# Windowed attention with group norm and a dynamic convolution: scores four groups ahead, and v computed into two halves of the partitions

**Profile.** One profiled execution on the slowest core, in us unless ns is written; L12 is line 12 of the kernel. 1 busy time (PEld: TensorE's weight loads), 2 busy tenths in 40 slices (PEclk: granted clock), 3 DMA queues, 4 the chain that ended last, 5 costly groups with the idle time before them and its releaser, 6 DMA issues.

```text
span 1663.7 us, 49474 instructions
## 1 busy us (share of the span) xinstructions
PE 1512.5 (91%) x19768; PEld 1063.3 (64%) x19768; DVE 1310.6 (79%) x2409; ACT 1080.2 (65%) x1750; POOL 1025.1 (62%) x838
## 2 busy tenths in 40 slices
PE   0799999989999999998979999999999999999896
PEld 0376767665657777765556767677556777777555
DVE  4599999865579999996457999998547888888644
ACT  0477777753657787873456777776256787787424
POOL 1278888870058888883016888888103898888500
PEclk9999999999999999999989999999899999999999
DMA  9122222235442222333551233222435111111165
GB/s 229 27 67 69 58 63 58 59 84 111 112 130 65 59 58 62 89 77 71 108 172 40 60 75 89 63 61 68 90 92 171 41 40 39 39 39 29 44 136 177
DMA packets 94574, 134.03 MB, mean 81 GB/s; under 512 B 18200, under 2 KB 67576, under 8 KB 93560
## 3 DMA queue, kind: packets, MB, share of 16 engines
q1 hardware_dynamic: 82536, 100.11, 23.7%
q10 hardware_dynamic: 11920, 32.36, 8.6%
HBM read 78.02 MB, written 27.70 MB: 64 GB/s over the span
## 4 chain that ended last, share of the span: by engine, by line
PE 53%; DVE 13%; POOL 11%; issue 10%; SPq 4%; DMA 4%; ACT 3%; POOLq 0%; ACTq 0%; DVEq 0%
PE ps_t L936 7%; PE ps_s L923 6%; PE ps_t L965 5%; PE ps_o L949 5%; POOL area L337 5%; PE ps_qk L906 5%; DVE area L701 4%; PE ps_s L1028 4%; PE ps_vy L958 4%; PE ps_vy L959 4%; PE ps_vy L912 3%; PE ps_qk L902 3%; DVE sm L710 3%; POOL area L351 2%; PE ps_o L1028 2%
## 5 line engine op out<-in xcount | busy, mean ns | idle before, releaser
L337 POOL TENSOR_TENSOR area<-area,mx 128x768 f32<-128x768 f32 x256 | 376.7, 1472 | 248.4 <-DVE mx L706 248.2
L342 POOL TENSOR_TENSOR area<-area,rc 128x768 f32<-128x768 f32 x256 | 376.4, 1471 | 52.1 <-DVE rc L714 52.0
L436 ACT ACTIVATE area<-area 128x768 f32<-128x768 f32 x256 | 215.8, 843 | 188.8 <-POOL area L337 187.7
L701 DVE TENSOR_TENSOR area<-ps_s,bias 128x768 f32<-128x768 f32 x256 | 244.9, 956 | 93.4 <-PE ps_s L923 87.5
L706 DVE TENSOR_REDUCE mx<-area 128x12 f32<-128x768 f32 x256 | 244.0, 953 | 8.9
L710 DVE TENSOR_REDUCE sm<-area 128x12 f32<-128x768 f32 x256 | 242.5, 947 | 3.9
L440 ACT ACTIVATE area<-ps_t 128x768 f32<-128x768 f32 x256 | 203.3, 794 | 45.8 <-PE ps_t L936 45.7
L936 PE MATMUL ps_t<-idn,area 128*128 128x128 f32 x1536 | 222.8, 281 | 0.8
L949 PEld LDWEIGHTS ps_o<-area,v 128*32 128x32 f32 x6144 | 124.7, 110 | 131.8 <-ACT area L440 97.6
L958 PEld LDWEIGHTS ps_vy<-wp,area 96*128 96x128 f32 x1024 | 160.8, 191 | 72.5 <-issue 58.3
L958 PE MATMUL ps_vy<-wp,area 96*128 96x96 f32 x1024 | 198.1, 275 | 5.5 <-ACT area L447 3.1
(11 more groups left out here) (135 smaller groups left out, 2144.5 us busy)
## 6 DMA issues: line engine op xcount, KB each, us to landing
x<-x ACTq DMA_DIRECT2D x64, 408.0 KB, 7.4
out<-x SPq DMA_DIRECT2D x60, 384.0 KB, 4.9
area<-toep SPq DMA_DIRECT2D x176, 128.0 KB, 3.4
slab<-in_x SPq DMA_DIRECT2D x32, 576.0 KB, 4.6
chunk<-in_x SPq DMA_DIRECT2D x96, 192.0 KB, 4.7
slab<-in_x SPq DMA_DIRECT2D x32, 192.0 KB, 4.9
x<-in_x SPq DMA_DIRECT2D x4, 768.0 KB, 18.1
x<-in_x ACTq DMA_DIRECT2D x4, 768.0 KB, 19.0
```

Source lines behind the costliest of these rows:

```text
L337: nc.gpsimd.tensor_tensor(s[i % 4], s[i % 4], mx[i % 4][:].unsqueeze(2).broadcast_to([P, GH, N]), ALU.subtract).then_inc(s_sub, 1)
L342: nc.gpsimd.tensor_tensor(s[i % 4], s[i % 4], rc[i % 4][:].unsqueeze(2).broadcast_to([P, GH, N]), ALU.mult).then_inc(s_p, 1)
L436: nc.scalar.activation(s[i % 4], s[i % 4], ACT.Exp).then_inc(s_exp, 1)
L701: tt(s[i % 4].rearrange("p (e j a) k -> p e j (a k)", e=2, a=2), ps_s[:, :, 0:2 * P].rearrange("p j (e n) -> p e j n", e=2), term, ALU.add ...
```

**Timings so far.**

| what | value |
|---|---|
| time, median of 3 runs | 1667.78 us (1663.07 to 1667.91) |
| time of the profiled execution | 1665.52 us, span 1663.7 us |
| TensorE matmul busy | 1512.5 us, 91% |
| TensorE weight load busy (overlaps) | 1063.3 us, 64% |
| VectorE busy | 1310.6 us, 79% |
| ScalarE busy | 1080.2 us, 65% |
| GpSimd busy | 1025.1 us, 62% |
| mean granted TensorE clock | 0.98 |

**Reference program.**

```python
x = x + window_attention(group_norm(x))   # 8x8 windows, shifted by 4; 6 heads of 16 channels
x = x + dynamic_depthwise_conv(group_norm(x))   # 7x7 taps per sample and channel

# window_attention, for every window of 64 tokens
q, k, v = split(xw @ qkv_w.T + qkv_b)
attn = softmax(q * 16**-0.5 @ k.T + bias[head] + mask)
out = (attn @ v) @ proj_w.T + proj_b
```

**Modification.** Scores are computed four slots ahead (`AHEAD` 4), still in four buffers; in a slot TensorE issues them behind keys and projection, or behind v and queries, and VectorE adds their bias at the end of its slot. GpSimd and ScalarE keep their distances (3 and 2 slots). ScalarE copies the transposed probabilities ahead of the exponential. v was computed two windows at a time with all 128 columns of a padded weight, and VectorE copied it out in four pieces a unit, each a window's half of the partitions and a parity of heads. Now every window has two products, one for even and one for odd heads, which go to the lower and the upper half of the partitions; ScalarE copies them out in two pieces a unit. The columns of the v weight are loaded in that order.

```diff
-AHEAD = 3
+AHEAD = 4
+VH = PAIRS * HD
 # tensor
             def val(ua, k):
                 wait_past(pe, s_y, ua - 1)
-                for p in range(UP):
-                    last = mm(ps_vy[:, P * p:P * (p + 1)], xn[k][:, P * p:P * (p + 1)], wqkv[:, 2 * C:],
-                              start=True, stop=True)
+                for wi in range(UW):
+                    for a in range(2):
+                        last = mm(ps_vy[N * a:N * (a + 1), VH * wi:VH * (wi + 1)], xn[k][:, N * wi:N * (wi + 1)],
+                                  wqkv[:, 2 * C + VH * a:2 * C + VH * (a + 1)], start=True, stop=True)
                 last.then_inc(s_vmm, 1)
                         transpose(i, n, DENSE if (first and k < 2) or (last and k >= 2) else 0)
-                        if not (last and i + AHEAD >= 2 * KU):
-                            pe.wait_ge(s_add, n + AHEAD)
-                            u = (h + AHEAD) // 2
-                            scores((h + AHEAD) % 2, n + AHEAD, ua + u, (k + u) % 2)
                         # h == 0: keys, project; h == 1: val, queries
+                        if not (last and i + AHEAD >= 2 * KU):
+                            pe.wait_ge(s_add, n + AHEAD)
+                            u = (h + AHEAD) // 2
+                            scores((h + AHEAD) % 2, n + AHEAD, ua + u, (k + u) % 2)
                         attend(h, n, ua, k % 2)
 # scalar
+            def evac_v(ua, i):
+                act.wait_ge(s_vmm, ua + 1)
+                for a in range(2):
+                    src = ps_vy[N * a:N * (a + 1), 0:UW * VH].rearrange("k (w d) -> k w d", d=HD)
+                    dst = v[i][N * a:N * (a + 1), :, :].rearrange("k w (j a d) -> k (w j) a d", a=2, d=HD)
+                    last = nc.scalar.activation(dst[:, :, a, :], src, ACT.Copy)
+                last.then_inc(s_v, 1)
-                        if not (last and i + AHEAD - 1 >= 2 * KU):
-                            exp(i + AHEAD - 1, n + AHEAD - 1)
                         evac_pt(n)
+                        more = not (last and i + 3 >= 2 * KU)
                         if h == 0:
                             if not (last and k >= 2):
                                 evac_k(ua + 2, k % 2)
+                            if more:
+                                exp(i + 3, n + 3)
                             # normalise
                         else:
+                            if not (last and k == KU - 1):
+                                evac_v(ua + 1, (k + 1) % 2)
                             # square, copy_rows
+                            if more:
+                                exp(i + 3, n + 3)
                             if not (last and k >= 1):
                                 evac_q(ua + 3, (k + 1) % 2)
 # vector
-            def evac_v(ua, i, w):
-                dve.wait_ge(s_vmm, ua + 1)
-                for par in range(2):
-                    src = ps_vy[N * w:N * (w + 1), :].rearrange("k (p j a d) -> k p j a d", p=UP, a=2, d=HD)
-                    dst = v[i][N * par:N * (par + 1), :, :].rearrange("k (p w) (j a d) -> k p w j a d", w=2, a=2, d=HD)
-                    last = nc.vector.tensor_copy(dst[:, :, w, :, par, :], src[:, :, 0:PAIRS, par, :])
-                last.then_inc(s_v, 1)
                         left = 2 * KU - 1 - i if last else AHEAD
-                        if left >= AHEAD:
-                            ahead = i + AHEAD
-                            add_bias(ahead, n + AHEAD, edge, int(bottom))
-                            row_max(ahead, n + AHEAD)
-                        if h == 1 and not (last and k == KU - 1):
-                            evac_v(ua + 1, (k + 1) % 2, 0)
-                        if left >= AHEAD - 1:
-                            row_sum(i + AHEAD - 1, n + AHEAD - 1)
-                            invert(i + AHEAD - 1, n + AHEAD - 1)
-                        if h == 1 and not (last and k == KU - 1):
-                            evac_v(ua + 1, (k + 1) % 2, 1)
+                        if left >= 2:
+                            row_sum(i + 2, n + 2)
+                            invert(i + 2, n + 2)
                         # h == 0: statistics of a chunk, evac_y
+                        if left >= AHEAD:
+                            ahead = i + AHEAD
+                            add_bias(ahead, n + AHEAD, edge, int(bottom))
+                            row_max(ahead, n + AHEAD)
```

More of the change, by code:

```diff
@@ L95, in conv_preact_kernel @@
         rc = [sb(f"rc{i}", [P, GH]) for i in range(4)]
-        wqkv = sb("wqkv", [C, 2 * C + P])
+        wqkv = sb("wqkv", [C, 3 * C])
         wp = sb("wp", [C, C])
@@ L206, in wait_past @@
                 eng.wait_ge(counter, count)
-        CONST_DMAS = 17
+        CONST_DMAS = 19
         def row_of(r):
@@ L326, in _ @@
         def _(pool):
-            nc.gpsimd.memset(wqkv[:, 3 * C:], 0.0)
             nc.gpsimd.memset(ones[:], 1.0).then_inc(s_cleared, 1)
@@ L363, in row @@
                         left = 2 * KU - 1 - i if last else AHEAD
-                        if left >= AHEAD:
-                            sub_max(i + AHEAD, n + AHEAD)
-                        if left >= AHEAD - 1:
-                            mult(i + AHEAD - 1, n + AHEAD - 1)
+                        if left >= 3:
+                            sub_max(i + 3, n + 3)
+                        if left >= 2:
+                            mult(i + 2, n + 2)
                         if h == 1 and not (first and k == 0):
@@ L379, in sample @@
                     pool.wait_ge(s_cleared, 3)
-                for i in range(AHEAD):
+                for i in range(3):
                     sub_max(i, WG * b + i)
-                for i in range(AHEAD - 1):
-                    mult(i, WG * b + i)
+                    if i > 0:
+                        mult(i - 1, WG * b + i - 1)
                 row(b, 0, True, False)
@@ L554, in sample @@
                             evac_q(UNITS * (b + 1) + i, i)
+                        if g == 11:
+                            evac_v(UNITS * (b + 1), 0)
                         if g in (13, 19):
@@ L582, in _ @@
             const(gm_w[:], gmat)
-            const(wqkv[:, 0:3 * C], qkv_wT)
+            const(wqkv[:, 0:2 * C], qkv_wT[:, 0:2 * C])
+            for a in range(2):
+                wv = qkv_wT[:, 2 * C:].rearrange("c (j a d) -> c j a d", a=2, d=HD)[:, :, a, :]
+                const(wqkv[:, 2 * C + VH * a:2 * C + VH * (a + 1)].rearrange("c (j d) -> c j d", d=HD), wv)
             for a in range(3):
@@ L601, in _ @@
             first_units(0)
+            act.wait_ge(s_cleared, 3)
             for i in range(2):
@@ L604, in _ @@
                 evac_k(i, i)
+                if i == 0:
+                    evac_v(0, 0)
             sample(0, False)
@@ L747, in row @@
                         left = 2 * KU - 1 - i if last else AHEAD
-                        if left >= AHEAD:
-                            ahead = i + AHEAD
-                            edge = ahead % (2 * KU) == 2 * KU - 1
-                            bottom = isinstance(r, int) and r + ahead // (2 * KU) == ROWS - 1
-                            add_bias(ahead, n + AHEAD, edge, int(bottom))
-                            row_max(ahead, n + AHEAD)
-                        if h == 1 and not (last and k == KU - 1):
-                            evac_v(ua + 1, (k + 1) % 2, 0)
-                        if left >= AHEAD - 1:
-                            row_sum(i + AHEAD - 1, n + AHEAD - 1)
-                            invert(i + AHEAD - 1, n + AHEAD - 1)
-                        if h == 1 and not (last and k == KU - 1):
-                            evac_v(ua + 1, (k + 1) % 2, 1)
+                        if left >= 2:
+                            row_sum(i + 2, n + 2)
+                            invert(i + 2, n + 2)
                         if h == 0:
@@ L770, in row @@
                                 evac_y(b, r if k > 0 else r - 1, (k - 1) % KU)
+                        if left >= AHEAD:
+                            ahead = i + AHEAD
+                            edge = ahead % (2 * KU) == 2 * KU - 1
+                            bottom = isinstance(r, int) and r + ahead // (2 * KU) == ROWS - 1
+                            add_bias(ahead, n + AHEAD, edge, int(bottom))
+                            row_max(ahead, n + AHEAD)
             def attention(b, stats):
@@ L775, in attention @@
                     row_max(i, WG * b + i)
-                for i in range(AHEAD - 1):
-                    row_sum(i, WG * b + i)
-                    invert(i, WG * b + i)
+                    if i > 0 and i < AHEAD - 1:
+                        row_sum(i - 1, WG * b + i - 1)
+                        invert(i - 1, WG * b + i - 1)
                 row(b, 0, True, False, stats)
@@ L851, in _ @@
             dve.wait_ge(s_cleared, 3)
-            for w in range(2):
-                evac_v(0, 0, w)
             def sample(b, last):
@@ L869, in sample @@
                             assert link.steps() == N_GN
```

(7 more changed lines are left out.)

**Effect.** The kernel now needs 2.0% more time.

The changed kernel takes 1700.84 us (1699.67 to 1703.51, 4 runs) against 1667.85 us before: ratio 1.0196, 95% interval 1.0169 to 1.0224. It is slower by 33 us. The profiled executions have spans of 1697.9 and 1663.7 us.

What follows compares the result with a forecast made beforehand. The prediction took TensorE as nearest to a bound in attention, 221.8 of 230 us busy. From 1668 us it took 12 for a shorter v product and 25 for recovered TensorE idle time: 1631 us, range 1597 to 1664.

Steps and rivals of the forecast that it cites:

- TensorE as the bound, with slack to give back: Attention stretch: TensorE nearest to a bound, 221.8 of 230 us busy, losing 0.33 us a unit behind full neighbours.
- the 0.2 us a unit to be won from TensorE's idle time: Attention units: 60% of TensorE's 0.33 us idle a unit comes back, 25 us over 128 units.
- VectorE was freed as forecast: Attention stretch: taking the v copies, 35.2 us, from VectorE leaves it 178.5 of 230 us busy.
- as predicted (204): Attention stretch: ScalarE gains 24 us of v copies and is busy 204 of 230 us, still under TensorE.
- The rival that was named: Attention units: ScalarE copies v before q, keys wait; at 0.35 us a unit net loss, about 1690 us; slower given 0.11.
- The sum: Whole kernel: 1668 - 12 - 25 = 1631 us, from the v product and TensorE's idle time.
- More groups ahead were taken as slack: Attention: scores a slot further ahead give bias, maximum, exponential and sum about 4 us more slack.
- The v product: TensorE in attention: v goes from 8 passes in 1.09 us to 32 narrower ones in 1.0 us, saving 12 us.
- The price of the v copies: ScalarE in attention: two copies of 384 columns a unit at 0.48 us each, 0.96 us a unit.
- The convolution: Convolution stage: hardly changes; no term in the forecast time.

**Why the prediction was wrong.**

The forecast was 1631 us, 37 us faster; the kernel became 33 us slower, 1700.84 us.

**Main cause.** The change slows the kernel in two places. At the start of each sample TensorE scores a fourth group ahead of the first transposes, and the first slot's scores wait for keys made in that slot: the four starts cost 113.8 us instead of 90.3, which is 23 of the 34 us between the profiled spans. Within a sample most units are a closed ring of 9.14 us, in which the next keys wait until ScalarE has copied v, squared, taken an exponential and copied q: the units take 11.4 us more than before. The ring needs the new order and the new v together: with v alone changed, in the old order, the kernel took 1660.42 us, and in the new order with v left as it was the units that no load disturbs took 8.64 to 9.0 us (that kernel as a whole took 1767.68 us for another reason: VectorE waited 93.0 us for the next sample's chunks). Copying q ahead of the exponential brought 1689.47 us; making the fourth group's scores and the keys behind the warm-up passes as well brought 1675.88 us. The two edits return 25 of the 33 us. What is left is the starts, still 11.2 us over before, less 5.0 us that the units then gain.

**TensorE as the bound, with slack to give back.** One step that failed is the 0.2 us a unit to be won from TensorE's idle time once VectorE was freed. VectorE was freed as forecast, 179.0 us of 230 against 178.5 predicted, and TensorE's waits for it went. But the slack was turned into a new wait, for q: with four engines near their limits, a shorter list on one shortens nothing while a ring through two others stays closed. Without the ring the step holds: with v alone changed, in the old order, the average unit was 0.12 us above TensorE's own list instead of 0.35 (8.99 against 8.87 us, before 9.07 against 8.72). Shares of busy time could not show this; ScalarE was busy for 203.5 us of the 230, as predicted (204), and yet it set the pace, because the order of its list put v, squares and an exponential between TensorE's queries and the copy of q.

**The rival that was named.** The prediction gave as its strongest opposite that q would be copied behind v and keys would wait for it through their one PSUM bank, 0.35 us a unit more than is won. The mechanism was right and was given too small a chance. The size was not: units became 0.09 us longer on average (11.4 us over 124 distances), and that its 1690 us came near the measured time is luck, as two thirds of the loss lie at the starts. The exponential, which the change moved from the front of the slot to the place right ahead of q, was not named as a link, and taking it out alone opened the ring.

**The sample starts.** The sum had no term for them, and no reason for leaving them out. More groups ahead were taken as slack, but a fourth group has to be filled four times, on a path where TensorE, VectorE, GpSimd and ScalarE take turns, and at a low clock: in the filling of the second sample the granted clock was 0.58 against 0.78 before. They cost 23 us.

**The v product.** It was to fall from 1.09 to 1.0 us, 12 us in all, and had the wrong sign. The 1.09 us from which it started is a piece of the chain of waits and runs to the end of the last pass; in TensorE's list the queries followed v's first pass by 1.00 us before the change and by 1.07 us after it. The queries behind the narrow passes also took longer, 1.03 us to the next product instead of 0.95. In the old order, with only v changed, TensorE's list for a unit so grew from 8.72 to 8.87 us: 0.15 us lost instead of 0.1 won, about 19 us over 128 units as an estimate. 33 ns a pass is more than attend's 24 ns (24 passes in 0.58 us), from which the forecast was taken. Why the narrow passes slow the queries behind them was not tried.

The Trainium skill, page "TensorE: Matmul & The Clock Gate", Part 1, says that matmuls do not start closer together than about 25 ns however narrow they are. Attend's 24 ns stands about there; v's 33 ns lies above it, so that floor alone does not set v's time.

**What held.** The price of the v copies was right: 485 ns each against 0.48 us estimated. The convolution and all else outside the starts and units stayed, 447.4 us against 448.1. And v alone, in the old order, made the kernel faster, 1660.42 us: freeing VectorE does pay, by 8 us instead of the 37 that were forecast for all.

**What to carry to other kernels.**

Before moving a copy to an engine with room, walk the ring: from a product through the copies that stand ahead of its own evacuation in that engine's list to the next product that needs its PSUM bank, and add up the durations; if the ring is longer than the bound engine's own list, it sets the pace, whatever the busy shares say. Put the copy that frees a bank ahead of work that is needed slots later, as with q and the exponential here (11 us for a swap). Price a changed product by the start of what follows it in its engine's list, and look at that one's time too: here the narrow v product cost 0.07 us itself and 0.08 us in the queries behind it. And price the filling of a deeper pipeline once for each time it is filled: here it cost more than the steady state, 23 us against 11.

The Trainium skill, page "Perfetto Trace Analysis", section "Optimizing Scalar/DVE Operations", advises that a saturated VectorE may hand work to ScalarE. The runs agree with it where ScalarE's list had room in its order (1660.42 us with v alone).

**What was not expected of the hardware.**

Narrower passes in two halves of the array did not beat wide ones: v's 32 passes of 64 by 48 took 1.07 us, in the old order and in the new, and the 8 of 128 by 128 took 1.00 us in the old order and 0.89 us in the new order with v left as it was (medians of the distance to the queries). The unchanged queries took 1.03 us to the next product behind the narrow passes and 0.95 us behind the wide ones.

A short gap at a sample's start can cost more than itself. After TensorE had waited 1.53 us for the keys in the second sample, the next transposes took 1.49 us, at a granted clock of 0.50, and the v product behind them 1.62 us, instead of 0.82 and 1.07 at full clock. It does not always happen: the four kernels whose first slot has this wait, 1.53 or 1.62 us, show slow transposes behind it in 7 of their 16 starts; the four without it show none in 16. What decides between the two was not tried.

With v's copies back on VectorE, in the new order, VectorE's waits for the next sample's chunks rose from 20.8 us in the changed kernel to 93.0 us, and three of four samples took over 40 us longer than the fourth, which loads none.
